# Last expert layer: the weights' raw pieces loaded into x's last twelve tiles, and split beside the first 512 tokens

### What is the reference?

```python
def _L3_ffn_ref(hidden_states, router_w, w_gate, w_up, w_down):
    E, K, I = 32, 8, 96
    x = hidden_states.reshape(-1, 256)
    probs = jax.nn.softmax(x @ router_w.T, axis=-1)
    rw, sel = jax.lax.top_k(probs, K)
    rw = rw / jnp.sum(rw, axis=-1, keepdims=True)
    for e in range(E):
        w_e = jnp.sum(jnp.where(sel == e, rw, 0), axis=-1)
        h = silu(x @ w_gate[e]) * (x @ w_up[e])
        acc = acc + h @ w_down[e] * w_e[:, None]
x = x + _L3_ffn_ref(_layernorm(x), ...)
```

### Which lines change?

The stage l3w now saves groups 5, 6, 7 and 0 of x, waits until 5 to 7 are in DRAM, and uses their twelve tiles as the four piece buffers. It loads five pieces and splits three. The other pieces are loaded and split inside the units of group 0, each three units ahead of the one with its number; TensorE waits for a piece where it first reads it. The SyncE queue loads piece n + 5 at unit n, saves groups 1 to 4 at unit 1, and at unit 25 loads the twelve tiles back in one transfer of 1.5 MB, for which the norm of groups 5 to 7 waits.

```diff
+    def load(self, sp, env, a, grouped, k):
+        g, kind = divmod(k, 3)
+        if k >= self.SLOTS:
+            sp.wait_ge(self.split_low, k - self.SLOTS + 1)
+        down = ...
+        sp.dma_start(self.raw(env, k), down if kind == 2 else grouped.grouped[kind, g]).then_inc(self.loaded[k % self.SLOTS], 16)
+    def high(self, nc, env, act, k):
+        g, kind = divmod(k, 3)
+        act.wait_ge(self.loaded[k % self.SLOTS], 16 * (k // self.SLOTS) + 16)
+        nc.scalar.activation(self.pieces_of(g)[0][kind], self.raw(env, k), ACT.Copy).then_inc(self.split_high, 1)
+    def low(self, nc, env, vec, k):
+        g, kind = divmod(k, 3)
+        vec.wait_ge(self.split_high, k + 1)
+        hi, lo = (part[kind] for part in self.pieces_of(g))
+        nc.vector.tensor_tensor(lo, self.raw(env, k), hi.bitcast(F32), ALU.subtract).then_inc(self.split_low, 1)
...
-                    for k, (kind, g) in enumerate(pieces):
...
+                    for k in range(self.SLOTS + 1):
+                        self.load(sp, env, a, grouped, k)
...
+                    for k in range(3):
+                        self.high(nc, env, act, k)
...
+                    for k in range(3):
+                        self.low(nc, env, vec, k)
...
+        LENT = GROUPS - w.SLOTS * w.PIECE // (Q4 * D)
+        def make_room(sp):
+            for q in (*range(LENT, GROUPS), 0):
+                save_x(sp, q)
+            for q in range(LENT, GROUPS):
+                sp.wait_ge(x_saved[q], 16)
+        w.start(nc, env, a, grouped, make_room)
...
                         load_weights_of(n)
+                        if n + w.SLOTS + 1 < PIECES:
+                            w.load(sp, env, a, grouped, n + w.SLOTS + 1)
                         if n == 1:
-                            for k in range(1, GROUPS):
+                            for k in range(1, LENT):
                                 save_x(sp, k)
+                        if n == UNITS + 1:
+                            lent = slice(Q4 * LENT, NT)
+                            sp.wait_ge(w.split_low, PIECES)
+                            sp.dma_start(env.x[:, lent, :], kept_x[:, lent, :]).then_inc(x_back, 16)
...
                         high(n)
+                        if n + 3 < PIECES:
+                            w.high(nc, env, act, n + 3)
...
                         low(n)
+                        if n + 3 < PIECES:
+                            w.low(nc, env, vec, n + 3)
```

More of the change, by code:

```diff
@@ L3213, in __init__ @@
         self.rt_parts = [st.sb(f"rt{i}", [P, DC, self.E], F32R) for i in range(2)]
+        self.loaded = [st.sem(f"loaded{g}") for g in range(self.SLOTS)]
+        self.split_high, self.split_low = st.sem("split_high"), st.sem("split_low")
     def router(self, c, part):
@@ L3228, in wait, with pieces_of, raw @@
         pass
-    def load_and_split(self, nc, env, a, grouped, on_sync):
-        pieces = [(kind, g) for g in range(self.G) for kind in range(3)]
+    def pieces_of(self, g):
+        cols, rows = slice(g * self.W, (g + 1) * self.W), slice(g * self.CH, (g + 1) * self.CH)
+        return [[self.gate_parts[part][:, :, cols], self.up_parts[part][:, :, cols], self.down_parts[part][:, rows, :]] for part in range(2)]
+    def raw(self, env, k):
+        how, sizes = (("p (j d) -> p j d", dict(d=D)) if k % 3 == 2 else ("p (c n) -> p c n", dict(c=DC)))
+        first = (NT * D - self.SLOTS * self.PIECE) + k % self.SLOTS * self.PIECE
+        return flat(env.x[:])[:, first:first + self.PIECE].rearrange(how, **sizes)
@@ new lines, in load @@
+    def load(self, sp, env, a, grouped, k):
+        g, kind = divmod(k, 3)
+        if k >= self.SLOTS:
+            sp.wait_ge(self.split_low, k - self.SLOTS + 1)
+        down = a["L3_ffn_w_down"].rearrange("e i d -> (e i) d")[g * self.W:(g + 1) * self.W, :].rearrange("(j p) d -> p j d", p=P)
+        sp.dma_start(self.raw(env, k), down if kind == 2 else grouped.grouped[kind, g]).then_inc(self.loaded[k % self.SLOTS], 16)
[3 more added lines that the diff above has]
+        nc.scalar.activation(self.pieces_of(g)[0][kind], self.raw(env, k), ACT.Copy).then_inc(self.split_high, 1)
@@ L3234, in load_and_split, with start @@
+    def low(self, nc, env, vec, k):
[3 more added lines that the diff above has]
+        nc.vector.tensor_tensor(lo, self.raw(env, k), hi.bitcast(F32), ALU.subtract).then_inc(self.split_low, 1)
+    def start(self, nc, env, a, grouped, on_sync):
         with Stage(env, "l3w") as st:
-            raw = [st.sb(f"raw{u}", [P, self.PIECE]) for u in range(self.SLOTS)]
             rn = st.sb("rn", [self.E, D])
@@ L3237, in load_and_split @@
             ps_r = st.ps("ps_r", [P, DC * self.E])
[L3238 to L3244, removed]
@@ L3246, in view @@
-            def view(k):
-                how, sizes = shape[pieces[k][0]]
-                return raw[k % self.SLOTS][:].rearrange(how, **sizes)
+            r_loaded, r_turned, r_split = (st.sem(n) for n in ("r_loaded", "r_turned", "r_split"))
             with nc.Block() as block:
@@ L3268, in _ @@
                     for c in range(DC):
-                        nc.tensor.transpose(ps_r[:, c * self.E:(c + 1) * self.E], rn[:, c * P:(c + 1) * P], env.ident[0:self.E, 0:self.E]).then_inc(r_turned, 1)
+                        ins = nc.tensor.transpose(ps_r[:, c * self.E:(c + 1) * self.E], rn[:, c * P:(c + 1) * P], env.ident[0:self.E, 0:self.E])
+                    ins.then_inc(r_turned, 1)
                 @block.scalar
                 def _(act):
-                    act.wait_ge(r_turned, DC)
+                    act.wait_ge(r_turned, 1)
                     nc.scalar.activation(self.rt_parts[0][:].rearrange("p c e -> p (c e)"), ps_r[:], ACT.Copy).then_inc(r_split, 1)
-                    for k, (kind, g) in enumerate(pieces):
-                        act.wait_ge(loaded[k % self.SLOTS], 16 * (k // self.SLOTS + 1))
-                        nc.scalar.activation(places(kind, g, 0), view(k), ACT.Copy).then_inc(high, 1)
+                    for k in range(3):
+                        self.high(nc, env, act, k)
                 @block.vector
@@ L3282, in _ @@
                     nc.vector.tensor_tensor(self.rt_parts[1][:].rearrange("p c e -> p (c e)"), ps_r[:], as_f32(self.rt_parts[0]), ALU.subtract).then_inc(r_split, 1)
[L3283 to L3286, removed]
+                    for k in range(3):
+                        self.low(nc, env, vec, k)
                     vec.wait_ge(r_split, 2)
+                    vec.wait_ge(self.split_low, 3)
 class GroupedWeights:
@@ L3325, in layer3_moe @@
         w = Layer3Weights(nc, st)
-        w.load_and_split(nc, env, a, grouped, lambda sp: save_x(sp, 0))
+        PIECES = 3 * w.G
+        LENT = GROUPS - w.SLOTS * w.PIECE // (Q4 * D)
+        x_back = env.sem("l3_x_back")
+        def make_room(sp):
[4 more added lines that the diff above has]
+        w.start(nc, env, a, grouped, make_room)
         UNITS = E * w.I // P
@@ L3473, in gate @@
                             pe.wait_ge(sg_ready, n - 1)
+                        if q == 0 and j % w.CH == 0:
+                            pe.wait_ge(w.split_low, j + 1)
                         hidden(n, ps_g, w.gate_parts, g_ready)
@@ L3478, in up @@
                             pe.wait_ge(h_done, n - 1)
+                        if n < UNITS and n % w.CH == 0:
+                            pe.wait_ge(w.split_low, n + 2)
                         hidden(n, ps_u, w.up_parts, u_ready)
@@ L3487, in down @@
                             pe.wait_ge(y_high, q)
+                        if q == 0 and j % w.CH == 0:
+                            pe.wait_ge(w.split_low, j + 3)
                         for d in range(DC):
@@ L3607, in norm @@
                         vec.wait_ge(x_saved[q], 16)
+                        if q >= LENT:
+                            vec.wait_ge(x_back, 16)
                         nc.vector.tensor_scalar(env.x[:, t, :], env.x[:, t, :], env.rstd[:, t:t + 1], env.nmr[:, t:t + 1],
```

### What does the profiler show before the change?

One profiled execution on the slowest core, in us unless ns is written; L12 is line 12 of the kernel. 1 busy time (PEld: TensorE's weight loads), 2 busy tenths in 40 slices (PEclk: granted clock), 3 DMA queues, 4 the chain that ended last, 5 costly groups with the idle time before them and its releaser, 6 DMA issues. The chain is left out here.

```text
span 3459.3 us, 65793 instructions
## 1 busy us (share of the span) xinstructions
PE 2808.0 (81%) x21026; PEld 1983.8 (57%) x21027; DVE 1892.7 (55%) x3886; ACT 1432.1 (41%) x3183; POOL 865.2 (25%) x867
## 2 busy tenths in 40 slices
PE   1999999997889373699956559948638999999998
PEld 0344444443767252567644548738527888888886
DVE  7899999992652587521355521164663434444333
ACT  0677777776222352323223315513332333333332
POOL 3022222100001455120310060155322333322332
PEclk9999999998999797599977579979868999999999
DMA  6133333322401100311230024431132222222222
GB/s 193 37 106 108 100 102 107 106 56 76 135 0 51 30 28 7 125 53 61 69 131 0 8 96 137 122 92 51 41 116 92 73 75 66 71 74 71 74 74 64
DMA packets 255163, 266.55 MB, mean 77 GB/s; under 512 B 51011, under 2 KB 207328, under 8 KB 254966
## 3 DMA queue, kind: packets, MB, share of 16 engines
q1 hardware_dynamic: 245750, 238.84, 23.0%
q0 software_dynamic: 9216, 25.12, 2.1%
HBM read 184.69 MB, written 83.76 MB: 78 GB/s over the span
## 5 line engine op out<-in xcount | busy, mean ns | idle before, releaser
L683 DVE TENSOR_REDUCE l0a_mx<-l0a_ps_a 128x4 f32<-128x1024 f32 x512 | 597.2, 1217 | 57.8 <-PE l0a_ps_a L559 51.3
L648 ACT ACTIVATE l0a_pr<-l0a_ps_e 128x512 f32<-128x512 f32 x1024 | 534.3, 600 | 116.3 <-PE l0a_ps_e L570 116.1
L3597 POOL TENSOR_TENSOR x_res<-x_res,l3f_wb 128x512 f32<-128x512 f32 x192 | 249.1, 1297 | 655.5 <-ACT x_res L3560 574.0
L3646 DVE TENSOR_TENSOR x_res<-x_res,l3f_ps_u 128x512 f32<-128x512 f32 x192 | 132.2, 688 | 370.2 <-POOL x_res L3597 370.2
L570 PE MATMUL l0a_ps_e<-l0a_q,l0a_k 128*128 128x256 bf16 x2048 | 325.1, 277 | 4.9 <-ACT l0a_pr L648 4.9
L3566 ACT ACTIVATE l3f_hh<-x_res 128x512 fp32r<-128x512 f32 x192 | 121.4, 632 | 443.5 <-DVE x_res L3646 443.5
L3463 PE MATMUL l3f_ps_g<-l3f_xt,l3e_gate 128*128 128x512 f32 x1152 | 303.3, 399 | 0.0
L3463 PE MATMUL l3f_ps_u<-l3f_xt,l3e_up 128*128 128x512 f32 x1152 | 294.4, 391 | 0.0
L586 PE MATMUL l0a_ps_m<-l0a_pr,l0a_v 128*20 128x256 f32 x4096 | 272.4, 384 | 0.1
L570 PEld LDWEIGHTS l0a_ps_e<-l0a_q,l0a_k 128*128 128x128 bf16 x2048 | 146.4, 98 | 196.6 <-ACT l0a_pr L648 129.4
L3491 PE MATMUL l3f_ps_y<-l3f_hh,l3e_down 128*128 128x512 f32 x768 | 239.2, 393 | 18.3 <-DVE l3f_hl L3652 18.3
(11 more groups left out here) (542 smaller groups left out, 5105.7 us busy)
## 6 DMA issues: line engine op xcount, KB each, us to landing
l3f_wb<-l_token_weights SPq DMA_DIRECT2D x128, 192.0 KB, 2.8
l3f_wb<-l_token_weights SPq DMA_DIRECT2D x128, 128.0 KB, 3.0
l0a_q<-l0a_qs SPq DMA_DIRECT2D x128, 96.0 KB
l0a_k<-l0a_ks SPq DMA_DIRECT2D x128, 96.0 KB
slots_in<-zero SPq DMA_DIRECT2D x1, 10240.0 KB, 33.1
l2e_xi<-slots_in SPq DMA_DIRECT2D x80, 128.0 KB, 2.1
slots_out<-l2e_yo SPq DMA_DIRECT2D x80, 128.0 KB, 1.7
l3f_wb<-l_token_weights SPq DMA_DIRECT2D x128, 64.0 KB, 2.6
```

Of the source, the lines that this page charges most:

```text
L648: nc.scalar.activation(pr[(i % 2) * G + g][:], ps_e[n % EB][:], ACT.Exp).then_inc(e_done, 1)
L683: nc.vector.tensor_reduce(mx[t % 2][:, :, 2 * gp:2 * gp + 2, i].rearrange("p c g -> p g c"), ps_a[gp][:], AX.X, ALU.max).then_inc(a_free, 1)
L3597: nc.gpsimd.tensor_tensor(h(n), h(n), wb[n % 2][:], ALU.mult).then_inc(m_done, 1)
L3646: nc.vector.tensor_tensor(h(n), h(n), ps_u[n % 2][:], ALU.mult).then_inc(h_done, 1)
```

### How long did it take before?

| | |
|---|---|
| median of the runs | 3454.31 us |
| profiled execution: time, span | 3461.12 us, 3459.3 us |
| PE / DVE / ACT / POOL busy in the span | 81% / 55% / 41% / 25% |
| ScalarE's and VectorE's part of one piece, median | 0.84 us, 0.96 us |
| save of 512 KB of x, issue to landing, median in this stretch | 5.7 us |
| load of a 384 KB piece, issue to landing, median | 3.9 us |
| GpSimd's, VectorE's (two) and ScalarE's (two) operations of a unit | about 1.3, 0.69 and 0.69, 0.60 and 0.63 us |
| silu's table loads around the exps of a group | 1.28 us each |
| TensorE busy, 2598.4 to 2620 us; granted clock | 15.20 of 21.60 us; 0.72 |
| TensorE busy, 3015 to 3440 us; granted clock | 422.64 of 425.00 us; 1.00 |

### Did it help?

The kernel now needs 0.70% less time.

The changed kernel takes 3431.75 us, the median of four runs (3430.25 to 3436.88), against 3456.36 us before, measured beside it (four runs, 3453.85 to 3460.19). The ratio is 0.9930 with a 95% interval of 0.9913 to 0.9948, so it is 24.6 us faster by the medians.

What follows compares the result with a forecast made beforehand. TensorE was taken to wait for the whole weight stage, then to be the limit itself; 23.5 + 2 - 1 - 1 = 23.5 us off 3454.3 gave 3431 us, range 3424 to 3438.

Steps and rivals of the forecast that it cites:

- The stage ends about 23.5 us earlier: Weight stage: only three pieces split, after the saves of x; end near 2562 us instead of 2585.91, about 23.5 us earlier.
- The 8.3 us from the first load's issue to the third low part: Weight stage: 8.3 us, read from the kernel before, added to the third save's landing near 2554 us.
- The wait for unit 2's routing weights shrinks by some 2 us: Less queued ahead at unit 1: 2 MB saves plus 0.8 MB pieces, not 3.5 MB; TensorE's 4.24 us wait shrinks some 2.
- TensorE hardly notices the pieces split beside it, but for 1 us at the unit with the exps: Group 0's units: 21 pieces cost ScalarE 0.84, VectorE 0.96 us per unit; silu half a microsecond later, TensorE hardly affected.
- The slack of 1.3 us between a low part and its down step: A settled unit: low part ends at 2640.66 us, down step starts at 2641.94, leaving 1.3 us to absorb the splits.
- The exps' unit loses 1 us: Unit with the exps: two table loads of 1.28 us already fill ScalarE, so a split there costs about 1 us.
- The load back at unit 25 costs 1 us: Unit 25: the 1.5 MB load stands ahead of routing weights in the queue and may cost 1 us.
- The way to the other side: the chain through ScalarE and VectorE sets the pace, and each of 21 splits adds 1.8 us: Rival in group 0: 21 splits at 1.8 us add 38 us, giving 3469 us; chance of slower by over 0.2%: 0.03.

Runs made afterwards that it cites:

- the other four kernels traced here: Changed kernel with all 24 pieces split in the stage (3455.18 us), or with splits beside units cut to 8 columns: ScalarE's copies, VectorE's subtractions, or both.

### Why was the prediction right in its total, and wrong in the parts?

The kernel became 24.6 us faster, 3456.36 to 3431.75 us, because TensorE no longer waits for 21 of the 24 weight pieces: the stage up to its last split fell from 39.5 to 14.2 us. The proof is the run that kept everything else, the borrowed tiles and the early saves of x included, and put the 21 pieces back into the stage: 3455.18 us, ratio 1.000 to the kernel before (0.9991 to 1.001).

- **The stage ends about 23.5 us earlier.** Right in kind, too small in size: 25.3 us. The 8.3 us from the first load's issue to the third low part were met exactly. What was mis-sized is the save of x ahead of it. The three saves were put at 1.0 us of issue each, as in the queue of seven saves of the kernel before, and at 5.7 us from issue to landing; the third was issued 0.9 us after the first and landed 4.4 us later. So the wait for them was over 5.5 us after the first save, not 7.2.
- **The wait for unit 2's routing weights shrinks by some 2 us.** It went from 4.24 to 0.37 us on TensorE, and GpSimd's product of unit 4 stands 3.5 us better, counted from the first gate step. With all pieces split in the stage, and none loaded or split beside the units, it was 5.7 us. That is more than the wait itself, as TensorE also ran slower behind it: the six matmuls of the down step took 2.69 us at a granted clock of 0.50 before, and 1.36 us at 1.00 in that run.
- **TensorE hardly notices the pieces split beside it, but for 1 us at the unit with the exps.** This step failed. ScalarE's and VectorE's work on them costs 6.4 us by unit 24: with both cut to 8 columns and all transfers kept, unit 24 stood 5.2 us ahead of the kernel before, counted from the first gate step; in the changed kernel it stood 1.2 us behind. The slack of 1.3 us between a low part and its down step was read from one unit, and a slack is used up if every unit takes a bit of it. The pace is what had to be compared: the loop from one silu to the next, through GpSimd's and VectorE's products, the high part and now a copy of 0.83 us, takes 4.34 us, and TensorE's own pace in a unit without other work is 4.08. Without the splits that loop took 3.34 us where it did not wait for TensorE (GpSimd's products of units 0 and 1 of the kernel before); with ScalarE's copies alone it took 4.11, and the rest is GpSimd's product, which the subtraction stretches from 1.29 to 1.51 us. The prediction took a unit to be 4.3 us, which is one with extra work on TensorE.
- **The exps' unit loses 1 us.** From unit 13 to 14 it took 7.52 us against 6.42 before, so 1.1. But other units lost about as much, where VectorE has more to do for the next group: 9 to 10, with a norm, took 5.45 us against 4.35, and 15 to 16, where the routing weights are scaled, 5.14 against 4.02.
- **The load back at unit 25 costs 1 us.** It cost nothing: from unit 24 to 27 the distance to the kernel before stays at 1.20 us.
- **The way to the other side: the chain through ScalarE and VectorE sets the pace, and each of 21 splits adds 1.8 us.** The chain did set the pace, but the size was not reached: 6.4 us are 0.3 us for each split, as most of a split fits into the time that the loop had spent waiting for TensorE.

So two gains were taken too small and one loss much too small, and by luck they balance: -25.5 to the first gate step, -3.5 to unit 4, +4.7 to unit 24 and +0.8 after unit 180 make -23.5, beside a forecast of -23.5. The +0.8 lies behind the issue of the output's last store, in code that the change doesn't touch: from there to the end of the span it is 4.5 us before, 5.4 us after, and 5.1 to 5.3 us in the other four kernels traced here. Its cause stays open.

### What carries over to other kernels?

Work moved off the critical path and beside a loop is free only if the loop that it joins, counted from one instruction of an in-order engine to the same one of the next round, stays shorter than the pace of the engine that limits; compare the two paces in the plainest round, not the slack in one. An engine can count as busy throughout and still follow another: count its instructions in the stretch. When buffer space is what keeps a preparation in a stage of its own, a tensor that must be saved anyway can lend it; here the wait for the early saves put the first load 5.9 us behind the stage's start instead of 0.9.

### What did the runs show of the hardware?

GpSimd's product (both inputs in SBUF) and some of VectorE's operations slow each other down. The product took 1.29 us beside no subtraction of a piece, 1.51 us where the subtraction still ran for 0.37 us after the product's start (2666.31 to 2666.68 in the changed kernel), and 2.02 us where it ran for 0.86 us (2668.86 to 2669.72, with ScalarE's copies cut): 0.22 and 0.73 us more, a good half and most of the overlap. The subtraction itself, also with both inputs in SBUF, took its 0.95 to 0.96 us each time. It works the other way too. In the changed kernel's timeline a norm of x, 0.41 us when alone, meets the product because the subtraction has pushed it there:

```profile
2620.60 0.96 DVE L3261 TENSOR_TENSOR l3e_down<-x_res,l3e_down 128x768 fp32r<-128x768 f32 x1
...
2621.48 1.50 DVE L3646 TENSOR_SCALAR x_res<-x_res,rstd,nmr 128x256 f32<-128x256 f32 x1
2621.54 1.28 POOL L3633 TENSOR_TENSOR x_res<-x_res,l3f_wb 128x512 f32<-128x512 f32 x1 [3.17 <-ACT x_res L3594]
...
2624.01 0.68 DVE L3684 TENSOR_TENSOR x_res<-x_res,l3f_ps_u 128x512 f32<-128x512 f32 x1
```

It takes 1.50 us and ends 0.16 us after the product (2622.98 and 2622.82), VectorE's other work follows late, and its own product starts 1.19 us after GpSimd's has ended; that is the jump at unit 10. Not every operation of VectorE is held: in the same kernel a subtraction with one input in PSUM (l3f_xt) that started 0.01 us after a product (2617.10 and 2617.09) took its usual 0.42 us, and the product 1.28.

The Trainium skill states this in "SBUF — State Buffer", section "Who interferes with whom": a VectorE instruction with two SBUF inputs contends with a GpSimd instruction that reads SBUF, as does a tensor_scalar in its two-port modes, and the one that loses blocks fully. The trace agrees in kind for the subtraction of a piece, which starts first and holds the product up for 0.73 of 0.86 us, and for 0.22 of 0.37; of the norm it shows that it is held until the product's end, though its record starts 0.06 us earlier.

A wait of TensorE can cost more than its length. Before, TensorE ran no matmul for the 4.24 us ahead of unit 2's down step; behind them the granted clock was 0.50, the lower of its two levels (1.2 of 2.4 GHz), for the six matmuls of that step, which took 2.69 us. Without that wait, with all pieces split in the stage, the same step took 1.36 us at 1.00; after the 0.37 us that are left in the changed kernel it took 1.46 us, also at 1.00.
